# Looking up the softmax normaliser by six low bits in two row halves of TensorE

**Profiler page.** The page is one execution under the profiler, slowest core; times in us unless marked ns, Lnnn a source line. Parts: engine busy times, 40 slices in busy tenths (PEclk is TensorE's granted clock), DMA queues, the critical chain, the costliest instruction groups (busy, mean ns, idle before and its releaser), DMA issues. The chain is left out here.

```text
span 2104.8 us, 44477 instructions
## 1 busy us (share of the span) xinstructions
PE 1825.8 (87%) x11807; PEld 1297.6 (62%) x11807; DVE 1496.7 (71%) x6667; ACT 772.6 (37%) x3715; POOL 1164.9 (55%) x1187
## 2 busy tenths in 40 slices
PE   7896888888888888888788789999999499999996
PEld 3464555555555555555455555666666399999996
DVE  7865888887887787878787667888788533433343
ACT  5564454544443444444444201111121133333332
POOL 0033777777777777777777466666555322223222
PEclk9998998998998888999999779999899699999998
DMA  7876888888898988888888698999988566655650
GB/s 234 258 241 187 253 259 246 260 250 250 274 279 267 279 271 270 272 271 273 271 271 265 142 332 297 319 331 322 319 302 291 196 220 195 207 195 195 203 179 26
DMA packets 294754, 524.88 MB, mean 249 GB/s; under 512 B 57616, under 2 KB 206514, under 8 KB 294364
## 3 DMA queue, kind: packets, MB, share of 16 engines
q1 hardware_dynamic: 220364, 297.73, 43.5%
q0 software_dynamic: 74128, 224.16, 35.0%
HBM read 404.15 MB, written 121.21 MB: 250 GB/s over the span
## 5 line engine op out<-in xcount | busy, mean ns | idle before, releaser
L333 POOL DMA_INDIRECT pool_mem<-node_tab,edges x592 | 582.7, 984 | 339.8 <-issue 173.7
L1805 POOL DMA_INDIRECT main<-node_tab,edges x230 | 230.3, 1001 | 186.5 <-PE psum L1975 110.2
L1135 PE MATMUL psum<-main 32*128 32x258 f32 x1568 | 217.1, 469 | 73.6 <-DVE main L1263 72.9
L1145 PE MATMUL psum<-pool_mem,ident 128*128 128x258 f32 x592 | 196.7, 461 | 36.2 <-DMA pool_mem<-node_tab,edges 36.1
L1039 ACT ACTIVATE main<-score_all,neg_max 128x8 f32<-128x8 f32 x98 | 29.6, 302 | 524.8 <-DVE neg_max L1294 516.2
L333 POOL DMA_INDIRECT main<-node_tab,edges x192 | 186.7, 972 | 58.5 <-issue 56.7
L2839 POOL DMA_INDIRECT out_dram<-pool_mem x56 | 56.9, 1016 | 281.1 <-DVE pool_mem L2936 281.1
L2869 PEld LDWEIGHTS psum<-pool_mem,main 128*128 128x128 f32 x1792 | 210.3, 193 | 3.3 <-issue 0.5
L2869 PE MATMUL psum<-pool_mem,main 128*128 128x128 f32 x1792 | 210.6, 276 | 0.1
L1168 PE MATMUL psum<-wkvT,main 128*128 128x512 f32 x392 | 199.8, 635 | 11.1 <-ACT main L1049 10.8
L1045 ACT ACTIVATE main<-main 128x64 f32<-128x64 f32 x784 | 197.9, 334 | 23.8 <-DVE main L1308 23.5
(11 more groups left out here) (285 smaller groups left out, 3484.1 us busy)
## 6 DMA issues: line engine op xcount, KB each, us to landing
main<-in_L_ffn_w_dram SPq DMA_DIRECT2D x64, 1024.0 KB, 5.6
main<-kept_rows SPq DMA_DIRECT2D x64, 768.0 KB, 7.4
kept_rows<-pool_mem SPq DMA_DIRECT2D x48, 768.0 KB, 5.7
main<-kept_rows SPq DMA_DIRECT2D x34, 640.0 KB, 6.9
kept_rows<-pool_mem SPq DMA_DIRECT2D x26, 640.0 KB, 5.2
node_tab<-pool_mem SPq DMA_DIRECT2D x49, 258.0 KB, 3.1
main<-proj_t SPq DMA_DIRECT2D x392, 32.2 KB
kept_rows<-main SPq DMA_DIRECT2D x16, 768.0 KB
```

Source lines behind the costliest of these rows:

```text
L333: g.indirect_dma_start(source_rows(k, u, ZW + D), None, node_tab, bass.IndirectOffsetOnAxis(ap=edges[:, 0, HALF * k + u:HALF * k + u + 1], ...
L1135: mm = pe.matmul(psum[:, Z_BANK[q], 0:ZW], hot_T[h][rows_q, j * P:(j + 1) * P], t_win[rows_q, h, :], start=True, stop=(pair in BY_VECTOR), ...
L1145: pe.matmul(psum[:, Z_BANK[u % GROUPS_W], 0:ZW], ident[:, :], source_rows(k, u, ZW), start=False, stop=True).then_inc(s_z, 1)
L1805: g.indirect_dma_start(rows_g(k)[:, u - keep_of(k), 0:n], None, node_tab, bass.IndirectOffsetOnAxis(ap=edges[:, 0, HALF * k + u:HALF * k + ...
```

**Starting point.**

| what | value |
|---|---|
| median of three runs | 2103.64 us (2098.73 to 2103.88) |
| span of the profiled execution | 2104.8 us |
| busy in the whole span: TensorE, VectorE, GpSimd | 87%, 71%, 55% |
| TensorE busy, VectorE busy, DMA engines busy, granted clock, 1250 to 1350 us | 90%, 82%, 92%, 0.92 |
| the same, 1350 to 1450 us | 93%, 86%, 97%, 1.00 |
| the same, 1450 to 1550 us | 91%, 83%, 90%, 0.90 |
| the same, 1550 to 1660 us (110 us long) | 87%, 81%, 81%, 0.90 |

**Reference program.**

```python
proj_s = feature @ W_s.T
proj_t = feature @ W_t.T
z = proj_s[src] + proj_t[dst]
z = jnp.where(z >= 0, z, NEG_SLOPE * z)
e = (z @ W_attn.T)[:, 0]
...
e_exp = jnp.exp(e - m[src])
denom = jax.ops.segment_sum(e_exp, src, num_segments=n)
alpha = e_exp / denom[src]
msg = feature[src] * alpha[:, None]
agg = jax.ops.segment_sum(msg, dst, num_segments=n)
return agg @ W_fc.T + b_fc
```

**Change tried.** Six low bits, two halves of TensorE's rows.

The table's row is now the low six bits of the source. The seventh bit joins the high bits: the table is 64 x 98, and stands twice, in partitions 0 to 63 and 64 to 127. Groups with even number use the upper half of the partitions and those with odd number the lower one, as two row tiles of TensorE, each with its own PSUM bank. The low bits are stored in an order in which a half's even and odd groups are each contiguous, and are fetched by two DMAs of 64 rows each. `look` of a half now waits until the picks of the half before are done. The wide table is made at the end of the second stage by four small matmuls, a maximum and a reciprocal; `wide_places` adds 49 to the high index of sources whose seventh bit is set.

```diff
+    LOW = P // 2
+    SIDES = P // LOW
+    WIDE = SIDES * NT
+    BYTES = SIDES * HALF // 4
...
-                    by_place = lo_rows[0, b * P * P:(b * P + n) * P].rearrange("(k j g c) -> j k g c", j=HALF // GROUPS_W, g=GROUPS_W, c=P)
+                    by_side = lo_rows[0, b * P * P:(b * P + n) * P].rearrange("(k s j g c) -> j s k g c", s=SIDES, j=HALF // GROUPS_W, g=GROUPS_W // SIDES, c=P)
                     for j in range(HALF // GROUPS_W):
-                        sp.dma_start(by_place[j, :, :, :], lo_f[j:n:HALF // GROUPS_W, b, :]).then_inc(s_edges, 16)
+                        for s in range(SIDES):
+                            sp.dma_start(by_side[j, s, :, :, :], lo_f[s * HALF // GROUPS_W + j:n:SIDES * HALF // GROUPS_W, b, :]).then_inc(s_edges, 16)
...
+        def low_columns(k):
+
+            return (looked_up(k) + SIDES - 1) // SIDES * P
+
+        def low_bytes(k, s):
+
+            first = (k * HALF + s * HALF // SIDES) * P
+            return lo_rows[0, first:first + low_columns(k)].partition_broadcast(LOW)
...
+                    for side in range(SIDES):
+                        for part in range(SIDES):
+                            pe.matmul(psum[side * LOW:(side + 1) * LOW, 0, P + part * HIS:P + (part + 1) * HIS], turned_sum[:, part * LOW:(part + 1) * LOW], join,
+                                      start=True, stop=True, tile_position=(0, side * LOW))
...
+                    def wide_places(first, last):
+                        wait(v, s_hot, 3 * (last // HALF))
+                        low, high = attr[:, 2, first:last], attr[:, 1, first:last]
+                        dve.then(v.tensor_scalar(low, low, LOW - 0.5, float(NT), ALU.is_gt, ALU.mult))
+                        dve.done(v.tensor_tensor(high, high, low, ALU.add))
...
+                    dve.done(v.tensor_scalar(tab_wide.rearrange("p (s n) -> p s n", s=SIDES), parts, 1.0 / BIG, None, ALU.max))
                     dve.then(v.tensor_copy(tab_sum[:, :], psum[:, 0, 0:NT]))
+                    dve.done(v.reciprocal(tab_wide, tab_wide))
...
+        def look_psum(u):
+
+            return psum[:, LOOK_BANK[u % SIDES], u // SIDES * WIDE:(u // SIDES + 1) * WIDE]
...
-                            n = looked_up(k) * P
-                            sp.dma_start(lo_row[k % R3][:, 0:n], lo_rows[0, k * HALF * P:k * HALF * P + n].partition_broadcast(P)).then_inc(s_lor[k % R3], 16)
+                            for s in range(SIDES):
+                                sp.dma_start(lo_row[k % R3][s * LOW:(s + 1) * LOW, 0:low_columns(k)], low_bytes(k, s)).then_inc(s_lor[k % R3], 16)
...
-                        wait(pe, s_lk3, k - 1)
+                        wait(pe, s_lk3, k)
                         for u in range(looked_up(k)):
-                            mm = pe.matmul(psum[:, LOOK_BANK[h], u * NT:(u + 1) * NT], lo_hotT[h][:, u * P:(u + 1) * P], tab_sum[:, :],
-                                           start=True, stop=True)
+                            side, i = slice(u % SIDES * LOW, (u % SIDES + 1) * LOW), u // SIDES
+                            mm = pe.matmul(look_psum(u), lo_hotT[h][side, i * P:(i + 1) * P], tab_wide[side, :], start=True, stop=True,
+                                           tile_position=(u % SIDES * LOW, 0))
...
-                        n = looked_up(k) * P
-                        wait(v, s_lor[k % R3], 16 * (k // R3 + 1))
+                        n = low_columns(k)
+                        wait(v, s_lor[k % R3], 16 * SIDES * (k // R3 + 1))
                         wait(v, s_look, k - 1)
-                        v.tensor_scalar(lo_hotT[h][:, 0:n], lo_row[k % R3][:, 0:n], row_id[:, :], None, ALU.is_equal).then_inc(s_loT, 1)
+                        v.tensor_scalar(lo_hotT[h][:, 0:n], lo_row[k % R3][:, 0:n], row_low, None, ALU.is_equal).then_inc(s_loT, 1)
...
-                            dve.done(v.scalar_tensor_tensor(out=sel[:, u, :], in0=count[:, 0:NT], scalar=attr[:, 1, HALF * k + u:HALF * k + u + 1],
-                                                            in1=psum[:, LOOK_BANK[h], u * NT:(u + 1) * NT], op0=ALU.is_equal, op1=ALU.mult,
+                            dve.done(v.scalar_tensor_tensor(out=sel[:, u, :], in0=count[:, 0:WIDE], scalar=attr[:, 1, HALF * k + u:HALF * k + u + 1],
+                                                            in1=look_psum(u), op0=ALU.is_equal, op1=ALU.mult,
```

More of the change, by code:

```diff
@@ L426, in _ @@
                 sp.wait_ge(s_zt, 16 * 6)
-                sp.wait_ge(s_edges, 16 * (8 + 2 * (FULL_B + 1)))
+                sp.wait_ge(s_edges, 16 * (8 + BYTES * (FULL_B + 1)))
                 for r in range(PROJ):
@@ L502, in edge_bytes @@
                         dve.done(v.tensor_copy(raw_f, raw_e))
-                        dve.done(v.tensor_scalar(raw_lo, raw_e[:, 0, :, :], P - 1, None, ALU.bitwise_and))
+                        dve.done(v.tensor_scalar(raw_lo, raw_e[:, 0, :, :], LOW - 1, None, ALU.bitwise_and))
                     elif n == 1:
@@ L516, in edge_block @@
                     if b == 0:
-                        v.wait_ge(s_edges, 16 * (8 + 2 * (FULL_B + 1)))
+                        v.wait_ge(s_edges, 16 * (8 + BYTES * (FULL_B + 1)))
                         dve.done(v.memset(attr[:, 0, ET:EC], PAD_NODE))
@@ L938, in graph_transformer_kernel @@
         row_shift = m.take(1)
-        lo_hotT = [m.take(HALF * P) for _ in range(2)]
-        sel = m.take(HALF, NT)
+        lo_hots_all = m.take(2 * HALF // SIDES * P)
+        lo_hotT = [lo_hots_all[:, h * HALF // SIDES * P:(h + 1) * HALF // SIDES * P] for h in range(2)]
+        sel = m.take(HALF, WIDE)
+        row_low = m.take(1)
         rsum_e = [m.take(HALF) for _ in range(2)]
         wide_alpha = [m.take(HALF) for _ in range(2)]
+        mixed = m.take(DC, D)
+        logits = m.take(G, NE)
+        expos = m.take(G, NE)
+        tmp = m.take(G, NE)
         xs = m.take(XS, D)
         hT = m.take(H_RING, D)
-        mixed = m.take(DC, D)
         bias_all = m.take(D)
@@ L951, in graph_transformer_kernel @@
         scratch_b = m.take(G)
-        logits = m.take(G, NE)
-        expos = m.take(G, NE)
         chosen = m.take(NE, G + 1)
@@ L956, in graph_transformer_kernel @@
         carry = m.take(NE, G + 1)
-        tmp = m.take(G, NE)
         stats = m.take(6)
@@ L979, in graph_transformer_kernel @@
         m = Arena(w3T[:, :, :].rearrange("p c j -> p (c j)"), DC * 3 * D)
-        lo_row = [m.take(HALF * P // 4).bitcast(U8) for _ in range(R3)]
+        lo_row = [m.take(HALF // SIDES * P // 4).bitcast(U8) for _ in range(R3)]
         def looked_up(k):
             return HALF if k < EARLY else keep_of(k)
+        def low_columns(k):
[3 more added lines that the diff above has]
+            return lo_rows[0, first:first + low_columns(k)].partition_broadcast(LOW)
+        tab_wide = count_i[:, 0:WIDE].bitcast(F32)
         s_rows = [sem(f"rows_in{i}") for i in range(PASS)]
@@ L1395, in _ @@
                         if k == HALVES - 3:
+                            wide_places(0, HALF * (k + 1))
                             wait(v, s_kst[(HALVES - 4) % RING], 16 * ((HALVES - 4) // RING + 1))
@@ L1399, in _ @@
                                 dve.done(v.memset(same_head[q * DH:(q + 1) * DH, q * DH:(q + 1) * DH], 1.0 / N))
+                    wide_places(HALF * (HALVES - 2), ET)
                     dve.wait()
@@ L1409, in _ @@
                     v.wait_ge(s_tab, HALVES + 1)
+                    parts = psum[:, 0, P:P + SIDES * HIS].rearrange("p (s n) -> p s n", s=SIDES)[:, :, 0:NT]
+                    dve.done(v.tensor_scalar(tab_wide.rearrange("p (s n) -> p s n", s=SIDES), parts, 1.0 / BIG, None, ALU.max))
                     dve.then(v.tensor_copy(tab_sum[:, :], psum[:, 0, 0:NT]))
+                    dve.done(v.reciprocal(tab_wide, tab_wide))
                 with v.Else():
@@ L2324, in _ @@
                     dve.done(v.memset(xs[0:32, 0, :], 0.0))
+                    for side in range(SIDES):
+                        rows_s = slice(side * LOW, (side + 1) * LOW)
+                        dve.done(v.tensor_scalar(row_low[rows_s, :], row_id[rows_s, :], -float(side * LOW), None, ALU.add))
                     dve.wait()
@@ L2383, in _ @@
                     route.wait()
-                    chunk_table(v, dve, Arena(lo_hotT[0], HALF * P))
+                    chunk_table(v, dve, Arena(lo_hots_all, 2 * HALF // SIDES * P))
                 with v.Else():
@@ L2802, in graph_transformer_kernel @@
             LAST_PIECE = len(PIECES) - 2
-            ROWS_AT = [*[16 * (len([c for c in range(LAST_PIECE + 1) if c % 2 == i and c != 2]) + (LAST_PIECE % 2 == i)) for i in range(2)], 16 * 4, 16 * 4, 16 * 6, 16 * (8 + 2 * (FULL_B + 1))]
+            ROWS_AT = [*[16 * (len([c for c in range(LAST_PIECE + 1) if c % 2 == i and c != 2]) + (LAST_PIECE % 2 == i)) for i in range(2)], 16 * 4, 16 * 4, 16 * 6, 16 * (8 + BYTES * (FULL_B + 1))]
             def rows_of(c):
```

**After the run.** The edit hardly moved the run time (-0.44%).

The changed kernel takes 2091.78 us (median of 9 runs, 2085.95 to 2103.25), the kernel before, run beside it, 2103.88 us. The ratio of the runs is 0.9956, with a 95% interval of 0.9936 to 0.9977: 9.3 us less (4.8 to 13.5), by 2103.88 us times the ratio's distance from 1. The profiled execution of the changed kernel has a span of 2089.9 us, 14.9 us less than that of the kernel before. The trace's span leaves out about 1.9 us of the measured time (2091.78 against 2089.9 us), so the profiled execution of before was some 3 us slower than its median.

What follows compares the result with a forecast made beforehand. The prediction took TensorE's look-ups, VectorE's picks and one-hots, and transfers to share the message pass's limit. Of up to 40 us saved on look-ups, with VectorE about even, it expected half, 20 us: 2083 us, range 2061 to 2104.

Steps and rivals of the forecast that it cites:

- about 2 us once: Outside the message pass: the wider table was forecast to add about 2 us, one time only.
- the look-up paid for its weight load: Message pass, TensorE: two passes of 49 columns at 0.136 us each, about as long as the weight load.
- a look-up pays for 128 weight rows: Message pass, TensorE: a look-up's cost was said to come from 128 weight rows, not from columns.
- half of 40 us: Message pass: overlapping look-ups save up to 40 us on the chain; VectorE and transfers let half, 20 us, arrive.
- 0.75 ns a column: VectorE's price, about 0.75 ns between 768- and 640-column one-hots; made 494 wider picks cost 18 us more.
- VectorE would come out even: Message pass: 18 us more for picks of 98 columns against 23 us less for shorter one-hots.
- No overlap and 18 us of longer picks on the chain: Message pass, strongest contrary case: TensorE gains nothing, longer picks add 18 us, about 2113 us; chance of slower 0.09.

**Why the prediction was right in the mechanism of the message pass and wrong in the sum.**

The main cause of the outcome has two parts. The two row halves of TensorE work side by side, which shortened the message pass by 21.3 us between the profiled executions (430.0 to 408.7 us from the first window sum to the last). The 14 extra stores of the low bits, far from there, start the scoring stage later by 7.6 us (195.0 to 202.6 us). The time fell by 9.3 us (4.8 to 13.5), where 20.6 us were forecast.

**The step that failed: everything outside the message pass was priced at "about 2 us once".** The forecast counted only the wider table there and put the 28 stores in place of 14 in the first stage at nothing. The queue that issues the stores takes about 0.6 us for each (median 592 ns), so the last is issued at 74.7 instead of 66.2 us. VectorE then waits 6.61 us, instead of 1.02 us, before it may overwrite the memory that the stores read, and goes on 7.4 us later. ScalarE meanwhile waits for the node table stores that stand behind them in the queue: 11.0 us in all from 45 to 100 us, instead of 4.2 us. Cutting each of the 14 stores in two in the otherwise unchanged kernel cost 7.1 us (3.4 to 10.9). Putting 14 stores back into the changed kernel brought the start of scoring to 192.3 us and the time to 13.0 us below the kernel before (8.4 to 17.6), still short of the 20.6 us, which points to the picks (below). In six traced kernels, scoring started at 195.0 and 192.3 us with 14 stores, and at 202.6, 199.4, 201.1 and 202.4 us with 28. The cost of the table, the term that was counted, does not show: from the first scoring matmul to the first window sum it is 1014.3 and 1017.1 us with the narrow table and 1011.5 to 1016.0 us with the wide one.

**Right: the look-up paid for its weight load, and two row halves overlap.** Six look-ups were forecast to fall from about 1.5 to 0.8 us; they fell from 1.54 to 0.91 us at full clock. With every look-up in the same half, a pass took 0.134 us again and the whole gain was lost (22 us by the ratios). Not so the words that a look-up pays for 128 weight rows: fewer rows do not make a weight load shorter. Loads of 64 rows took 195 ns on the mean and loads of 128 rows 201 ns, at the same mean granted clock of 0.92. The Trainium skill's page "TensorE: Matmul & The Clock Gate" says in its section on LDWEIGHTS that the load's time goes by columns and not by contraction rows; the trace agrees.

**Right in kind: much of TensorE's saving would not arrive.** The forecast let half of 40 us arrive. TensorE's look-ups fell by 52 us (134.5 to 82.8 us busy), and the pass by 21 us in the traces; the time gained 13.0 us where the stores stayed at 14. On the chain of waits they fell from 19.4% to 4.9%, and VectorE's picks rose to 15.4% and GpSimd's gathers to 10.9%.

**Mis-sized: VectorE did not come out even.** The forecast took 0.75 ns a column from the low-bit one-hots and so 18 us for the wider picks against 23 us saved on shorter one-hots, so that VectorE would come out even. A pick grew by 50 ns for 49 columns, 1.02 ns each, which is 25 us over 502 picks; the one-hots fell from 55.8 to 38.5 us, 17 us. So VectorE has about 8 us more to do, and it binds: with picks cut back to 49 columns the time fell by a further 8.8 us (about 2 to 16 us). The Trainium skill's page "Vector Engine (DVE) Microarchitecture Reference" gives 1.0417 ns a column in "Measured stream behaviour on trn2", and the picks agree with it. By that figure, an estimate from the page, the 494 picks that the forecast counted would have cost 25 us instead of 18 us. The price taken from the one-hots was that of another instruction, which has one source, of bytes. Nor did it hold for them: 384 columns took 443 ns where 768 had taken 673 ns, which is 0.60 ns a column.

**A price that does not add up.** No overlap and 18 us of longer picks on the chain were said to give about 2113 us; 2103.6 plus 18 is 2122 us. With every look-up in one half the kernel took 2111.64 us, with the shorter one-hots and the 28 stores in it.

**What stays open.** The parts add up to 14.9 us between two profiled executions, of which some 3 us are the slower execution of before; the ratio of the runs gives 9.3 us (4.8 to 13.5). The message pass's own gain is therefore known only as 13 us by time (the kernel with 14 stores, 8.4 to 17.6) and as 21 us by the traces. Two traces without the change to the look-ups show 430.0 and 429.6 us for its window sums, two with it 408.7 and 400.8 us, these at granted clocks of 0.92 and 0.95. Whether VectorE's wait or ScalarE's alone would have moved the start of scoring was not separated. What the second fetch of low bits for each half costs was not tried.

**What to carry to other kernels.**

When a change alters how data is laid out for a fast stage, price the stage that writes that layout as well: count the DMA instructions it adds, multiply by the issue time in the queue's own rows, and look for who waits for the last of them and for what stands behind them in the queue. Here, where a matmul was about as short as its weight load, two row tiles side by side cut the time by some 40% (1.54 to 0.91 us), and row tiles one after another gained nothing. Take VectorE's price per column from the very kind of instruction that grows, and before counting on a saving look at how near the other engines are to their limit in that stretch.

**What was not expected of the hardware.**

Issuing these stores took as long for half the bytes: the median of the 14 stores was 600 ns and of the 28 half-sized ones 592 ns, so cutting them in two doubled their time on the queue. The same queue issued the store of a node table tile, 258 KB against 8 KB for a store of low bits in the kernel before, in 339 ns at the median, as its row in the changed kernel says:

```profile
L374 SPq DMA_DIRECT2D node_tab<-pool_mem x49: 319/339/639, 19.2 to 140.3; - x49
```

Between the stores of low bits its rows are nearer to each other (start us, us):

```profile
71.57 0.58 SPq L411 DMA_DIRECT2D moe_in<-zeros  x1
72.25 0.41 SPq L374 DMA_DIRECT2D node_tab<-pool_mem  x1
72.70 2.59 SPq L408 DMA_DIRECT2D lo_rows<-attr  x4
```

A store of zeros, 258 KB as well, takes 0.58 us there, a node table tile 0.41 us and four stores of low bits 2.59 us. So it is not the bytes that set the issue time. The stores of low bits differ from those of the node table in that they take every second or fourth partition, move 128 bytes from each and write them in a nested order; which of these costs the extra 0.2 us was not separated.
